# Output rows stored in two column halves from two queues, with all lower residual adds on VectorE

### What is the reference?

```python
def _sweep(x, K, pad, reverse):
    if reverse:
        x = x[:, ::-1]
    xs = jnp.swapaxes(x, 0, 1)
    def step(prev, xi):
        new = xi + jax.nn.relu(_slice_conv(prev, K, pad))
        return (new, new)
    _, rest = lax.scan(step, xs[0], xs[1:])
    ...

y = jnp.transpose(x, (0, 2, 3, 1))
y = _sweep(y, kernel_td, PAD_W, False)      # rows, downwards
y = _sweep(y, kernel_dt, PAD_W, True)       # rows, upwards
y = jnp.swapaxes(y, 1, 2)
y = _sweep(y, kernel_lr, PAD_H, False)      # columns, to the right
y = _sweep(y, kernel_rl, PAD_H, True)       # columns, to the left
...
x = x + _L0_conv_ref(_gn(x), ...)           # stem, middle, head
x = x + _L1_conv_ref(_gn(x), ...)           # sweeps
```

### What was edited?

Each output row is stored in two pieces of 64 columns. ScalarE's queue stores the upper pieces, 64 stores of 128 KB for each half, each group once GpSimd has added to it, which is during the last sweep. VectorE alone does all lower adds. SyncE's queue stores the lower pieces; for s = 1 it takes those of partitions 0 to 63 (hp = 0) and ScalarE's queue, behind its upper ones, those of partitions 64 to 127. The next half's rows wait for all upper stores once, and for each group's own 8 lower ones.

```diff
--- before.py
+++ after.py
@@ -914,8 +914,10 @@
         turned = [sem(f"turned{c}") for c in range(CHAINS)]
         res_in = [sem(f"res_in{m}") for m in range(OUTS)]
         upper_added = sem("upper_added")
-        added = {"dve": sem("added_dve"), "pool": sem("added_pool")}
-        out_done = [sem(f"out_done{q}") for q in range(2)]
+        lower_added = sem("lower_added")
+        upper_out = sem("upper_out")
+        lower_out = [sem(f"lower_out{m}") for m in range(OUTS)]
+        lower_out_act = [sem(f"lower_out_act{m}") for m in range(OUTS)]
 
 
         LINES = 2 * (2 * STEPS + 1)
@@ -923,13 +925,6 @@
         FIRSTW = 2 * STEPS + 1
 
         RESLOADS = 2 * 2 * HB
-
-        POOL_GROUPS = [list(range(1, OUTS))] * (HALVES - 1) + [[2, 5]]
-
-        def adder(s, m):
-            who = "pool" if m in POOL_GROUPS[s] else "dve"
-            mine = [n for n in range(HALVES * OUTS) if (n % OUTS in POOL_GROUPS[n // OUTS]) == (who == "pool")]
-            return who, mine.index(s * OUTS + m) + 1
 
         def group_sum(s, m, side, eng, engine):
 
@@ -938,7 +933,13 @@
                 v = y[:, BLOCK * (1 + m * OUTBLOCKS):BLOCK * (1 + (m + 1) * OUTBLOCKS)]\
                     .rearrange("p (n j a) -> p a n j", j=W2, a=2)[:, dx, :, side * SIDEW:(side + 1) * SIDEW]
                 last = engine.tensor_tensor(v, v, res[:, m, dx].rearrange("p i b j -> p (i b) j"), ALU.add)
-            last.then_inc(upper_added if side else added[adder(s, m)[0]], 1)
+            last.then_inc(upper_added if side else lower_added, 1)
+
+        def rows_of(s, m, p, hp, side):
+            dst = out[2 * p + s].rearrange("c (i a) w -> a c i w", a=2)
+            src = y[hp * C:(hp + 1) * C, BLOCK:].rearrange("p (i b w) -> p b i w", b=HB, w=W)
+            rows, wide = slice(m * OUTBLOCKS, (m + 1) * OUTBLOCKS), slice(side * 2 * SIDEW, (side + 1) * 2 * SIDEW)
+            return dst[hp, :, rows, wide], src[:, p, rows, wide]
 
         def row(h, c):
             return y[:, bass.ds(h * LINE + c * N, N)].rearrange("p (b j) -> p b j", j=W2)
@@ -979,15 +980,6 @@
                                          src[:, hp, m * OUTBLOCKS:(m + 1) * OUTBLOCKS, b,
                                              side * SIDEW:(side + 1) * SIDEW]).then_inc(res_in[m], 16)
 
-            def store(s, m):
-                for hp in range(2):
-                    for p in range(PAIRS):
-                        dst = out[2 * p + s].rearrange("c (i a) w -> a c i w", a=2)
-                        sp.dma_start(dst[hp, :, m * OUTBLOCKS:(m + 1) * OUTBLOCKS, :],
-                                     y[hp * C:(hp + 1) * C, BLOCK:].rearrange("p (i b w) -> p b i w", b=HB, w=W)
-                                     [:, p, m * OUTBLOCKS:(m + 1) * OUTBLOCKS, :]).then_inc(out_done[m % 2], 16)
-
-            STORES = 2 * PAIRS
             for s in range(HALVES):
                 if s == 0:
                     for r in range(INFLIGHT):
@@ -1001,16 +993,21 @@
                     sp.wait_ge(upper_added, s * OUTS + m + 1)
                     load_res(s, m, 0)
                 for m in range(OUTS):
-                    who, count = adder(s, m)
-                    sp.wait_ge(added[who], count)
-                    store(s, m)
+                    sp.wait_ge(lower_added, s * OUTS + m + 1)
+                    for p in range(PAIRS):
+                        for hp in range(1 if s + 1 == HALVES else 2):
+                            dst, src = rows_of(s, m, p, hp, 0)
+                            sp.dma_start(dst, src).then_inc(lower_out[m], 16)
                     if s + 1 < HALVES:
-
-                        sp.wait_ge(out_done[m % 2], 16 * STORES * (m // 2 + 1))
+                        if m == 0:
+                            sp.wait_ge(upper_out, 16 * 2 * PAIRS * OUTS)
+                        sp.wait_ge(lower_out[m], 16 * 2 * PAIRS)
                         next_rows(s + 1, 2 * m)
                         next_rows(s + 1, 2 * m + 1)
-            for q in range(2):
-                sp.wait_ge(out_done[q], 16 * STORES * HALVES * OUTS // 2)
+            sp.wait_ge(upper_out, 16 * 2 * PAIRS * OUTS * HALVES)
+            for m in range(OUTS):
+                sp.wait_ge(lower_out[m], 16 * PAIRS * (2 * HALVES - 1))
+                sp.wait_ge(lower_out_act[m], 16 * PAIRS)
 
         @block.scalar
         def _(act):
@@ -1047,6 +1044,18 @@
                         turn(it * -1 + (H2 - 2), 1, 1, c, it * 2 + (base + 3))
                 for c in range(CHAINS):
                     turn(0, 0, 0, c, base + 1 + STEPS)
+
+                for m in range(OUTS):
+                    act.wait_ge(upper_added, s * OUTS + m + 1)
+                    for p in range(PAIRS):
+                        for hp in range(2):
+                            dst, src = rows_of(s, m, p, hp, 1)
+                            act.dma_start(dst, src).then_inc(upper_out, 16)
+                for m in range(OUTS if s + 1 == HALVES else 0):
+                    act.wait_ge(lower_added, s * OUTS + m + 1)
+                    for p in range(PAIRS):
+                        dst, src = rows_of(s, m, p, 1, 0)
+                        act.dma_start(dst, src).then_inc(lower_out_act[m], 16)
 
         @block.tensor
         def _(pe):
@@ -1138,8 +1147,7 @@
                 for c in range(CHAINS):
                     dve.wait_ge(y_ready[c], (s + 1) * SUMS)
                 for m in range(OUTS):
-                    if m not in POOL_GROUPS[s]:
-                        group_sum(s, m, 0, dve, nc.vector)
+                    group_sum(s, m, 0, dve, nc.vector)
 
         @block.gpsimd
         def _(pool):
@@ -1148,10 +1156,6 @@
                     pool.wait_ge(y_ready[c], s * SUMS + RL * STEPS + W // 2 - 1)
                 for m in range(OUTS):
                     group_sum(s, m, 1, pool, nc.gpsimd)
-                for c in range(CHAINS):
-                    pool.wait_ge(y_ready[c], (s + 1) * SUMS)
-                for m in POOL_GROUPS[s]:
-                    group_sum(s, m, 0, pool, nc.gpsimd)
 
 
 # ---- launch: weights laid out for the chip, constants of the shapes, one core ----
```

### What did one profiled run look like?

How to read it: one execution, slowest core, us unless ns; L and a number is a source line. 1 busy time by engine, 2 the same in 40 slices (tenths; PEclk the granted TensorE clock), 3 DMA queues, 4 the chain that set the end, 5 groups by cost and what they waited for, 6 DMA issues and landing times. The chain is left out here.

```text
span 3134.3 us, 59488 instructions
## 1 busy us (share of the span) xinstructions
PE 2775.7 (89%) x21646; PEld 2512.2 (80%) x21646; DVE 1821.1 (58%) x4907; ACT 673.3 (21%) x1513; POOL 445.2 (14%) x283
## 2 busy tenths in 40 slices
PE   5989966536999999999999996999999999999980
PEld 2435622216999999999999996999999999999980
DVE  6677399994444444466666663444444566666661
ACT  0166432226000555400000002200555300000000
POOL 0054177770000000000000403000000000000410
PEclk9999986867999999999999998999999999999995
DMA  6400057779600000000000418850000000000518
GB/s 269 173 17 1 28 160 210 209 207 266 96 3 0 0 0 0 0 0 0 0 0 0 76 31 241 215 80 0 0 0 0 0 0 0 0 0 0 86 35 200
DMA packets 445717, 204.17 MB, mean 65 GB/s; under 512 B 274928, under 2 KB 439024, under 8 KB 439408
## 3 DMA queue, kind: packets, MB, share of 16 engines
q1 hardware_dynamic: 445680, 203.75, 24.7%
HBM read 136.59 MB, written 67.11 MB: 65 GB/s over the span
## 5 line engine op out<-in xcount | busy, mean ns | idle before, releaser
L1056 PE MATMUL bank<-line,taps 128*128 128x128 f32 x20320 | 2274.8, 274 | 44.0 <-DVE line L1091 42.3
L1056 PEld LDWEIGHTS bank<-line,taps 128*128 128x128 f32 x20320 | 2273.9, 191 | 44.8 <-DVE line L1091 42.7
L1079 DVE SCALAR_TENSOR_TENSOR line<-bank,y 128x128 f32<-128x128 f32 x2032 | 675.4, 332 | 1059.5 <-PE bank L1056 1055.0
L1081 DVE SCALAR_TENSOR_TENSOR y<-bank,y 128x128 f32 (+1 forms) x1520 | 565.2, 372 | 0.0
L1036 ACT ACTIVATE y<-fresh 64x128 f32 (+1 forms) x1024 | 326.6, 319 | 655.1 <-DVE fresh L1081 649.1
L940 POOL TENSOR_TENSOR y<-y,res 128x1024 f32<-128x1024 f32 x50 | 124.5, 2523 | 2227.2 <-DVE y L1081 2122.4
L755 PE MATMUL bank<-z,c 128*128 128x512 f32 x256 | 174.7, 848 | 115.2 <-ACT g L783 111.8
L755 PEld LDWEIGHTS bank<-z,c 128*128 128x128 f32 x256 | 67.6, 276 | 221.5 <-ACT g L783 151.5
L1025 ACT ACTIVATE y<-y,gn_bias,gn_scale x128 | 93.7, 802 | 675.7 <-DMA y<-x_rows 674.5
L1081 DVE SCALAR_TENSOR_TENSOR fresh<-bank,y 128x128 f32<-128x128 f32 x512 | 143.2, 280 | 0.0
L855 DVE SCALAR_TENSOR_TENSOR x<-fly,xc 128x512 f32<-128x512 f32 x96 | 128.9, 1393 | 12.5 <-POOL fly L800 12.5
(11 more groups left out here) (143 smaller groups left out, 841.4 us busy)
## 6 DMA issues: line engine op xcount, KB each, us to landing
xb<-in_x SPq DMA_DIRECT2D x16, 2048.0 KB, 16.9
xc<-in_x SPq DMA_DIRECT2D x32, 1024.0 KB, 5.9
x_rows<-x SPq DMA_DIRECT2D x64, 512.0 KB, 7.6
y<-x_rows SPq DMA_DIRECT2D x32, 1024.0 KB, 8.4
res<-x_rows SPq DMA_DIRECT2D x512, 64.0 KB, 2.7
out<-y SPq DMA_DIRECT2D x128, 256.0 KB, 4.8
taps<-in_kern SPq DMA_DIRECT2D x1, 1280.0 KB, 5.3
mat<-in_mats SPq DMA_DIRECT2D x1, 384.0 KB, 7.6
```

The lines of the kernel that those rows point to most:

```text
L1056: last = nc.tensor.matmul(sums(c, sweep, parity), taps[:, sweep * SHIFTS + d, :], line[:, c, :, d:d + W2], start=(d == 0), stop=(d == SHIF ...
L1079: nc.vector.scalar_tensor_tensor(out=inner(line, c), in0=sums(c, sweep, parity), scalar=0.0, in1=src, op0=ALU.max, op1=ALU.add).then_inc(l ...
L1081: nc.vector.scalar_tensor_tensor(out=dst, in0=sums(c, sweep, parity), scalar=0.0, in1=src, op0=ALU.max, op1=ALU.add).then_inc(y_ready[c], 1)
```

### How fast was the old version?

| | us |
|---|---|
| time, median of 3 runs (3135.20 to 3137.64) | 3135.85 |
| profiled execution, its own time | 3136.05 |
| its span | 3134.3 |
| PE busy | 2775.7 (89%) |
| DVE busy | 1821.1 (58%) |
| POOL busy | 445.2 (14%) |
| upper adds on POOL begin, s = 0 and s = 1 | 1733.97 and 2901.25 |
| last sweep ends, s = 0 and s = 1 | 1876.63 and 3043.92 |
| res loads of the lower half issued, s = 0 and s = 1 | 1738.78 to 1825.78 and 2906.07 to 2993.07 |
| first matmul of the sweeps of s = 1 | 1904.79 |
| one lower add on DVE, shortest / median / longest | 1.209 / 1.218 / 3.414 |

### What was predicted before the run?

Output traffic was taken to bound the kernel's end: a tail of 53 us in place of 90.3 saves 37 us, plus 8 between the halves, 45 in all. Forecast 3092 us, with 8 chances in 10 for 3078 to 3122.

### Did it help?

New time over old: 0.9823, so faster.

The changed kernel takes 3080.86 us (median of 4 runs, 3080.65 to 3080.94) where the kernel before takes 3136.47 us beside it: a ratio of 0.9823, 95% interval 0.9806 to 0.984, or 55.6 us less. The profiled execution has a span of 3078.8 us, where that of before had 3134.3 us.

What follows compares the result with a forecast made beforehand.

Steps and rivals of the forecast that it cites:

- The predicted reason: Kernel's end: output traffic bounds it, and moving half of the bytes into the last sweep makes the tail 37 us less.
- a straight line: Packet cost in the tail: from 13.0 ns for 128 bytes and 33.9 ns for 512, 256 bytes cost about 20 ns.
- the way to the slower side: Tail: a written 256-byte packet costs 68 ns, so packets take 139 us and the kernel 3182 us; slower had chance 0.08.
- the case that both cost the same 34 ns: Tail: 256-byte packets cost as much as 512-byte ones, giving about 83 us and a kernel of 3120 us, still faster.
- the tail's store term: Tail: 32,768 packets at 20 ns over 16 engines take 41 us, or about 47 us at a share near 0.87.
- The step between the halves: Start of the second half: 6 us from an earlier start and 2 us from GpSimd not running beside the copies.
- VectorE's 16 adds: Between the halves: 16 x 1.22 us after 1876.7 set the second half's start at about 1897.
- the shorter stores: Between the halves: stores of half the bytes let the next rows come some 8 us sooner.
- the first group of adds: Start of the tail: 2.6 us ahead of the stores.
- the rest as hidden: Tail: the 16 adds of DVE, at most 1.31 us each, take 21 us and stay hidden.

### Why was the prediction right, and where it was off?

The forecast was 3092 us, between 3078 and 3122; the measured time is 3080.86 us.

**The main cause of the gain is that half of the output's bytes are stored during the last sweep.** The predicted reason holds. With these bytes stored early, but all other stores on one queue and in the order of before, the 64 stores of the tail took 47.0 us in place of 81.9: 35 of the 46 us by which the tail, from the end of the last sweep to the end of the span, became shorter. And with the early stores held back until the last sweep was over, in an otherwise unchanged kernel, the time went from 3080.86 back to 3133.41 us; about 8 us of that are an estimate for the uneven load, as ScalarE's queue then had 96 of the 128 stores. The sweep pays nothing for the early stores: TensorE runs 361 matmuls in 40 us with and without.

The tail can be followed from kernel to kernel. It is 90.4 us before; 52.1 with the early stores and VectorE alone on the adds; 48.9 when, in addition, the stores of the two halves of the partitions alternate on the one queue; and 44.4 with the second queue, as changed. The forecast for the last of these was 53.

**That a short packet costs less than a long one, about 20 ns for 256 bytes, was right.** It was a straight line between 13.0 ns (128 bytes, loads) and 33.9 ns (512 bytes, stores); the changed tail shows 19.5 ns of packet time, and 19.0 on one queue (a share of 0.88 at 190 GB/s). The forecast named as the way to the slower side that a packet of 256 bytes could cost twice one of 512; that did not happen. It also priced the case that both cost the same 34 ns, at a tail of 83 us and 3120 us in all; by its own terms (a share of 0.87, 2.6 us ahead and 3 us behind) that tail is 86 us, and the kernel about 3123. The Trainium skill ("DMA: Bandwidth & Descriptors", Specifications) gives 512 bytes as the least transfer for the full rate, with a read-modify-write below it. The runs agree that the rate falls (two queues store rows of 512 bytes at 285 GB/s, pieces of 256 bytes at 216), but a short packet still passes in less time than a long one, 18.6 ns against 26.6 (54.5 us x 16 / 32,768). Whoever splits rows without moving any of them out of the tail does not gain by it, though: with two queues and whole rows the tail is 67.0 us (3042.87 to 3109.9), and with all bytes in 256-byte packets it was 97.4 us, or some 8 us less by the estimate for evenly loaded queues, which is about the 90.4 us of before.

**The step that failed is the tail's store term: about 47 us at a DMA share of 0.87, against 38.15 us measured.** The forecast took the share that packets can fill from the kernel before, which has one queue, and gave the second queue no part in it: the issue of stores was not the limit before (a store of 256 KB left every 1.28 us), so a second queue seemed to bring nothing. But once a store is 128 KB, one queue leaves one every 0.688 us and the issue of one takes 647 ns of that, so issue does set the pace, and it holds the share at 0.88. Two queues fill the engines to 1.03. Taking the second queue away cost 4.1 us (3085.0 us, 64 stores in 44.05 us), and storing one half of the partitions after the other in each group a further 3.0 us (3087.96 us, 47.0 us). That 47.0 us is the figure of the forecast is no merit of it: no row showed the share of 0.87 (the kernel before has 0.84), and it fits a kernel with one queue and not the one that was forecast. With whole rows, in the kernel before, the same two steps are worth more: alternating the halves of the partitions on its one queue gave 70.4 us for the stores in place of 81.9 (3124.74 us), and one queue for each half 54.5 us (3112.62 us). So the change's gain is not a sum of parts that can be had each by itself: going from one queue, halves in turn, to two queues gives 24 us with whole rows but only 7.1 us (3087.96 to 3080.86) once half of the bytes are gone.

**The step between the halves was mis-sized slightly: 8 us forecast, 10.3 us measured**, and its parts were named rightly. The first matmul of the second half comes 18.7 us after the sweep in place of 28.2. The forecast had VectorE's 16 adds set that start at about 1897; they end at 1895.80, and ScalarE's first rows are ready in the same moment, so both bind. The next half's rows are loaded 7.9 us sooner after the sweep (10.0 in place of 17.8 us). The forecast gave 8 us to the shorter stores; with GpSimd sharing the adds again the load comes at 12.2 us, so that 2.2 us of it are due to the adds. In that run 3.8 us of the 10.3 are lost, and the other 6.5 stay with the shorter stores.

**What the adds bring to the tail was counted only in part.** The forecast had 2.6 us for the first group of adds, which was right (2.4 us, and 4.55 before), and counted the rest as hidden. With VectorE alone they are. With GpSimd sharing them again the tail is 4.1 us longer (48.5 us): the first store leaves 2.2 us later, and then both queues run dry until the next group is done, 6.7 us behind the first store, with a DMA share of 0.35 in between. Stores of half the bytes are quick enough to wait for shared adds.

Together: 46.0 from the tail and 10.3 from the second half, less 0.8 ahead of both, is 55.5 us between the profiles; 45 were forecast. The two parts were both forecast too small, so neither error hid the other.

### What carries over to other kernels?

Output that is final before the last stage ends can be stored during that stage, if the stage leaves the DMA engines time for it, even where this cuts rows into pieces of 256 bytes; the pieces cost more per byte (216 against 285 GB/s here) and less per packet, so here it paid only for what really left the tail. Before that, look at a tail of stores for a DMA share below 1: here the order of the stores alone was worth 12 us, and a second queue, with one half of the partitions on each, 24 us, without any split. Ask for each size of store what one queue can issue: 0.69 us for a store was no limit at 256 KB and set the pace at 128 KB. Where all later work hangs on the first group of a shared elementwise job, let the faster engine do it alone: two engines on it made its first group 2.2 us later, and left the queues dry before the second.

### What did the runs show of the hardware that was not expected?

- Stores that read only partitions 0 to 63, and then only 64 to 127, go at 203 GB/s from one queue; alternating between these on the same queue gives 235 GB/s, and one queue for each 285 GB/s. For 256-byte packets it is 181, 190 and 216 GB/s. The Trainium skill ("SBUF — State Buffer", Door 1: The DMA port swizzle) says that partitions 0 to 63 reach 8 of the 16 ports and 64 to 127 the others; 16 ports are given 435 GB/s, so half of them would be an estimated 218 GB/s. The runs agree with it in that, for whole rows, 203 lies below this and the rates with both halves in flight above; that ports are the cause was not tried by itself, and the halves are also the odd and even rows of the output, so where the stores write changes with the order too.
- A second queue raised the rate where issue was no limit: whole-row stores of 256 KB have a shortest issue of 637 ns and left one queue 1.10 us apart even with alternating halves, and two queues took 15.9 us off them. The Trainium skill ("DMA: Bandwidth & Descriptors", Issuing engines are not separate DMA queues) says that issuing from several engines saves only issue time; this case's runs differ for these stores, and the measurement decides. For stores of 128 KB, where one queue issued at its own pace, the 4.1 us of the second queue can be issue time. What the second queue lifts for the larger ones was not settled.
- Two engines adding at once were slower on the first group than one: VectorE's first group took 4.55 us beside GpSimd and 2.4 us alone.
